# Joining the key and value weights between the turns of x's two halves

### What is the reference?

```python
# x: (4, 512, 128); H, KVH, D = 16, 4, 8; QL, KVL = 64, 32
def attn(x, Wqa, Wqb, Wkva, Wkvb, Wout, bout):
    q = (x @ Wqa @ Wqb).reshape(b, s, H, D)
    kv = (x @ Wkva @ Wkvb).reshape(b, s, KVH, D, 2)
    k, v = (kv[..., 0], kv[..., 1])
    q, k = _rope(q), _rope(k)
    ...  # causal softmax(q k * D ** -0.5) v
    return out @ Wout + bout
x = x + attn(layernorm(x), ...)
x = x + ffn(layernorm(x), ...)
```

### What was edited?

The join of the key and value weights stands between the two turns. The filler behind the first turn stays, there is one behind the second turn, and the one behind the join is gone. The products wait for each half of the turned x by itself, and ScalarE copies the joined weights ahead of the second half.

```diff
-            for half in range(2):
+            def copy_turned(half):
+
                 act.wait_ge(xt_full, half + 1)
                 nc.scalar.activation(x_t[:, 2 * half * P:2 * (half + 1) * P], bank(half)[:, 0:2 * P], ACT.Copy).then_inc(xt_done, 1)
 
+            copy_turned(0)
             act.wait_ge(wkv_full, 1)
             nc.scalar.activation(wqkv[:, P:P + 2 * G * D], bank(6)[:, 0:2 * G * D], ACT.Copy).then_inc(wkv_done, 1)
+            copy_turned(1)
...
-            for half in range(2):
+
+            def turn(half):
+
                 pe.wait_ge(x_in[half], 16)
                 for i in range(2):
                     last = nc.tensor.transpose(bank(half)[:, i * P:(i + 1) * P], x_sb[:, 2 * half + i, :], ident_f[:, :])
                 last.then_inc(xt_full, 1)
-                keep_warm(1, HEAD_WARM)
...
+            turn(0)
+            keep_warm(1, HEAD_WARM)
             pe.wait_ge(wa_summed, 1)
             join_weights(slice(QL, QL + KVL), 2 * G * D, bank(6), wkv_full)
+            turn(1)
             keep_warm(1, HEAD_WARM)
-            pe.wait_ge(xt_done, 2)
             pe.wait_ge(wkv_done, 1)
             for t in range(KT):
+                pe.wait_ge(xt_done, t // 2 + 1)
                 last = nc.tensor.matmul(kv_ps[:, t, :], x_t[:, t * P:(t + 1) * P], wqkv[:, P:P + 2 * G * D], start=True, stop=True)
```

### What did one profiled run look like?

The page is one execution under the profiler, slowest core; times in us unless marked ns, Lnnn a source line. Parts: engine busy times, 40 slices in busy tenths (PEclk is TensorE's granted clock), DMA queues, the critical chain, the costliest instruction groups (busy, mean ns, idle before and its releaser), DMA issues.

```text
span 48.7 us, 1517 instructions; the slowest of 8 cores (47.1 to 48.7 us)
## 1 busy us (share of the span) xinstructions
PE 43.2 (89%) x592; PEld 28.8 (59%) x594; DVE 29.6 (61%) x102; ACT 26.3 (54%) x61; POOL 16.7 (34%) x65
## 2 busy tenths in 40 slices
PE   3999999987998968989999999999799699999900
PEld 1334368853525825556776778885646468889700
DVE  2205820859919999898979754404095896549130
ACT  0913520235289643997978997953356724940000
POOL 3989599100083467136552742400014000000000
DMA  0381066994000000000000000000000000000012
GB/s 0 49 278 63 0 7 19 161 426 201 0 0 0 0 0 20 0 7 0 13 0 0 0 13 0 0 20 0 0 0 0 0 0 0 0 13 0 0 34 74
DMA packets 1128, 1.71 MB, mean 35 GB/s; under 512 B 128, under 2 KB 992, under 8 KB 1120
## 3 DMA queue, kind: packets, MB, share of 16 engines
q1 hardware_dynamic: 720, 1.32, 12.2%
q10 hardware_dynamic: 400, 0.28, 2.0%
HBM read 1.47 MB, written 0.13 MB: 33 GB/s over the span
## 4 chain that ended last, share of the span: by engine, by line
PE 77%; ACT 10%; DVE 3%; issue 3%; DVEq 1%
PE ps L1069 16%; PE ps L1041 11%; PE ps L1217 7%; PE ps L919 5%; PE ps L1007 5%; PE ps L1209 4%; PE ps L984 4%; PE ps L1224 3%; PE ps L1062 2%; PE ps L1092 2%; PE ps L1077 2%; PE ps L1082 2%; ACT probs L486 2%; ACT v_aug L478 2%; ACT q_max_t L464 2%
## 5 line engine op out<-in xcount | busy, mean ns | idle before, releaser
L705 DVE TENSOR_REDUCE neg_max<-ps 128x2 f32<-128x512 f32 (+3 forms) x16 | 12.2, 818 | 1.8 <-PE ps L991 1.8
L1069 PE MATMUL ps<-const-bfloat16-1.0 128*128 128x512 bf16 x30 | 10.7, 464 | 1.0 <-PEq L1295 0.8
L486 ACT ACTIVATE probs<-ps 128x1024 f32<-128x1024 f32 (+1 forms) x12 | 10.3, 885 | 0.7 <-PE ps L1015 0.6
L1041 PE MATMUL ps<-probs,v_aug 128*32 128x64 f32 (+2 forms) x256 | 5.9, 235 | 0.0
L1069 PEld LDWEIGHTS ps<-const-bfloat16-1.0 128*128 128x128 bf16 x32 | 3.4, 115 | 3.5 <-issue 2.4
L1041 PEld LDWEIGHTS ps<-probs,v_aug 128*32 128x32 f32 x256 | 4.7, 109 | 1.0 <-issue 0.3
L984 PE MATMUL ps<-k_t,q_t 64*128 64x256 bf16 (+3 forms) x32 | 4.2, 301 | 0.3 <-ACT probs L486 0.2
L919 PE MATMUL ps<-ident_b,q_parts 128*128 128x128 bf16 x32 | 3.8, 222 | 0.6 <-ACT q_t L456 0.4
L1007 PE MATMUL ps<-q_max_t,k_t 64*128 64x128 bf16 (+1 forms) x72 | 4.0, 224 | 0.0
L314 POOL TENSOR_TENSOR rstd<-ve,neg_half 128x4 f32<-128x4 f32 (+1 forms) x2 | 1.8, 919 | 5.9 <-DVE ve L817 5.4
L1217 PE MATMUL ps<-u_t,wbig 128*128 128x256 f32 x16 | 3.8, 381 | 0.0
(11 more groups left out here) (153 smaller groups left out, 80.7 us busy)
## 6 DMA issues: line engine op xcount, KB each, us to landing
wbig<-w_big SPq DMA_DIRECT2D x1, 902.0 KB, 7.1
x_sb<-x SPq DMA_DIRECT2D x2, 128.0 KB, 3.5
tab<-tables ACTq DMA_DIRECT2D x1, 112.5 KB, 3.6
wa<-w_a ACTq DMA_DIRECT2D x1, 96.0 KB, 3.6
row_sb<-rows SPq DMA_DIRECT2D x1, 68.0 KB, 5.2
y<-y_sb SPq DMA_DIRECT2D x1, 64.0 KB, 1.6
y<-y_sb ACTq DMA_DIRECT2D x1, 64.0 KB, 1.6
```

Of the source, the lines that this page charges most:

```text
L486: nc.scalar.activation(probs[:, g, :, UNIT_PLACES[u], :], score_banks(("exp", g, u))[:, :, 0:n].rearrange("p i (s c) -> p i s c", c=P), AC ...
L705: last = nc.vector.tensor_reduce(neg_max[:, g, block, :], score_banks(("max", g, u))[:, :, at:at + (block + 1) * P], AX.X, ALU.max, negate ...
L1041: last = nc.tensor.matmul(pv_ps[32 * h:32 * h + 32, :].rearrange("p (t q) -> p t q", q=HALF) [:, first:last_block + 1:step, :], v_aug[:, j ...
L1069: nc.tensor.matmul(bank(warm_bank)[:, 0:cols], nc.const_aps.tensor(1.0, [P, P], BF16), nc.const_aps.tensor(1.0, [P, cols], BF16), start=Tr ...
```

### What were the times without the change?

| before | |
|---|---|
| median of 3 runs | 50.46 us (50.4 to 51.27) |
| profiled execution: its own time | 50.54 us |
| profiled execution: span of the slowest core | 48.7 us (the eight: 47.1 to 48.7) |
| PE, DVE, ACT, POOL busy | 43.2, 29.6, 26.3, 16.7 us |
| chain that ended last | PE 77%, ACT 10%, DVE 3%, issue 3% |
| PE from 1 to 6 us | busy throughout |
| DVE idle until its first read of the kv products (L608) | 1.41 us, until 8.63 us |
| PE idle before the expansion of keys (L945), waiting for DVE | 0.26 us, until 11.88 us |
| granted TensorE clock, all cores | 1.000 |

### Did it help?

New time over old: 1.042, so slower.

The changed kernel takes 52.55 us (median of 4 runs, 52.39 to 52.63) against 50.87 us (50.4 to 51.33). The ratio is 1.042, 95% interval 1.037 to 1.046: slower.

What follows compares the result with a forecast made beforehand. One TensorE chain, without idle before the first kv product at 7.44 us, was taken to bound the kernel; starting it at 6.93 to 7.04 saves about 0.44, nine tenths at the end: 50.46 - 0.4 = 50.05 us, range 49.75 to 50.55.

Steps and rivals of the forecast that it cites:

- No wait for either copy: Before the kv products: ScalarE's copies of weights and second half end in time, so the 0.08 us gap goes too.
- the products 0.40 to 0.51 us earlier: First product of keys and values on TensorE starts at 6.93 to 7.04 us in place of 7.44; 0.44 as estimate.
- the join at 0.81 us: On TensorE's path from the first filler's end at 5.37 us: the join counted as 0.59 + 0.22.
- Its last subtraction, 50.46 - 0.4: End of kernel: nine tenths of the estimated 0.44 us saving expected there, written as 50.05 us.
- TensorE's rate rises about there: TensorE near 7 us: rise read from a filler taking 0.43 us at 5.79 and 0.32 at 7.04.
- The filler taken off the path: Ahead of the kv products on TensorE: the change removes one filler, of 0.43 or 0.32 us, from the path.
- The way to the other side: One filler fewer delays TensorE's rise; kv products onward up to twice as long for some 2 us; 51.2 us; chance 0.03.

### Why was the prediction wrong?

Forecast: 0.4 us saved, 50.05 us, slower by over 2% with a chance of 0.03. Measured: 52.55, ratio 1.042.

**The main cause.** With the change TensorE stays at 1.2 GHz on one to three of the eight cores of each execution (until 13.0 to 13.2 us in the profile), where it used to rise to 2.4 GHz by 6.7 us on every profiled core. Such a core has a span of 50.5 to 50.8 us against 46.7 to 47.9 for the others, and the slowest core sets the time. What brings this about is that the join, four short matmuls in 1.05 us at the low rate, comes sooner: it starts at 5.11 to 5.17 us on the late cores, in place of 5.97 or later on cores at the low rate before; in all these runs that also means less other work of TensorE ahead of it. With two more fillers ahead of the join, still between the turns, the kernel took 50.47 us, ratio 0.999, and no core in 80 was late. In the old order with the filler ahead of the join taken away (join at 5.54 us) it took 52.70 us, and 6 of 32 were late, so it is not the place between the turns. Nor is it the number of fillers: the changed order with all three fillers of before took 54.22 us with 7 of 32 late, and the old order with two, its join at 5.97 us, had none.

**No wait for either copy, and the products 0.40 to 0.51 us earlier: right.** Core 5 had the high rate from before the first turn in both profiles, so it shows the change without the clock. Its products of keys and values start at 5.41 us in place of 5.83, and its expansion of keys at 9.88 in place of 10.27: 0.42 and 0.39 saved. Its span is 46.8 in place of 47.1. The two timelines, before and after:

```profile
5.83 1.08 PE L1092 MATMUL ps<-wqkv,x_t 128*128 128x64 f32 x8
...
5.41 1.08 PE L1100 MATMUL ps<-wqkv,x_t 128*128 128x64 f32 x8
```

The forecast put the join at 0.81 us, read where the rate rises inside it; it takes 0.58 on core 5 and 1.05 on a late core. In the saving this cancels, since the join stands on the path before and after. (Its last subtraction, 50.46 - 0.4, gives 50.06 and not 50.05.)

**"TensorE's rate rises about there" (near 7 us): the step that failed.** I read the rise from the slowest core, and the sum that gave 50.05 us treats it as an instant that the kernel does not move. The trace before has eight cores, and on them the rise lies anywhere from 3.5 to 6.7 us. The slowest core is just the one where it comes last. On the three cores where it had not come by 5.1 us, in the profile after, it did not come until 13.0 to 13.2. The step to check was what the engine does in that range, on the unluckiest core.

**The filler taken off the path: right for the new order only.** The forecast counts one filler as time saved. In the new order the copy of the joined weights runs under the second turn, and core 5 shows the saving. In the old order the filler behind the join stood in a wait of 0.41 us for that copy: given up alone it saved nothing ahead of the products, and TensorE fell back to 1.2 GHz on 18 of 32 cores, against 12 of 168 before; the kernel took 51.49 us, ratio 1.020 (1.017 to 1.022).

**The way to the other side, a late rise at 51.2 us: right in kind, mis-sized and given too small a chance.** The forecast gave it as the strongest rival, let the low rate last some 2 us more, and left it a chance of 0.03. The rate rose at 13.0 to 13.2 us, over 6 us behind the latest rise before (6.7 us). From the products of keys and values to the expansion of keys that costs 2.24 us against a core of the same profile that rose at about 5.0 us; with the 0.98 us up to the products that makes 3.2. Against the slowest core before, 48.7 us, it is 50.6 - 48.7 = 1.9, and the kernel's time moved by about as much (50.54 to 52.52 us in the two profiled executions). That it came from one filler fewer, as the forecast had it, is not what the runs showed: with all three fillers back in the new order the cores were late too.

**The low rate at the head.** Every profiled core started with fillers 0.43 us apart and rose later, between 3.5 and 6.7 us over the eight cores of one execution before. The Trainium skill's page "TensorE: Matmul & The Clock Gate", section "Part 1: The HAM clock gate", says that the low rate is the default, that activity releases it, and that the instant varies from run to run. The traces agree on the default and show such a spread between the cores of one execution. The same section of the Trainium skill puts the cost of the ramp below 1% of a typical kernel's span. Here the measurement decides: a late core lost 3.2 us of 50.6 on top of what every core pays.

**What stays open.** How TensorE judges its own activity was not measured. That a join at 5.1 to 5.5 us gives late cores and one at 5.97 none is shown; why the limit lies between them is not. An early join does not hold back every core: with it, cores still rose as late as 5.8 us (join at 5.11) and 6.45 us (join at 5.54), and which core will be late cannot be told from its trace up to the join. A later join always had more turns and fillers ahead of it, so its start and the work ahead of it are not told apart. Four fillers with an early join were not tried. Nor is it shown why the kernel with three fillers behind the first turn had no falls back to 1.2 GHz in 10 executions, while on the same chip 7 of 13 executions of the kernel before had one or two such cores (median of all 13: 51.15 us against 50.47).

### What carries over to other kernels?

On a kernel of many cores, read where TensorE's rate rises on every core, by the duration of one repeated matmul, and take the latest as the one that a change can lose. Moving short matmuls ahead of that instant was not a neutral reordering here: 0.4 us saved on a core cost 3.2 us on a quarter of them. A filler that stands in a wait costs nothing there, so look for the wait behind it before giving it up.

### What did the runs show of the hardware?

- A PE (TensorE's matmuls) that the profile shows as busy throughout can stay at 1.2 GHz. Core 0 of the changed kernel is busy in all of 4 to 11 us and has not risen by then; most of that time went to the turns, the joins and the products. The rise came at about 13.2 us among fillers of 512 columns.
- A PE that has risen can fall back without being idle for long. In the old order with the filler behind the join gone, the longest gap of core 1 ahead of the fall was 0.41 us, and its granted clock was 0.50 from 10 to 13 us.
- The granted clock reads 1.000 over the head of every core, also where a filler takes 0.43 us, and shows 0.50 only after a fall. The mean per core (1.000 against 0.965) thus marks cores that fell back, at 48.9 to 49.7 us, but not late ones, at 50.4 and more.
